# Each layer's weights in nine transfers by columns instead of one

**Profile.** The page is one execution under the profiler, slowest core; times in us unless marked ns, Lnnn a source line. Parts: engine busy times, 40 slices in busy tenths (PEclk is TensorE's granted clock), DMA queues, the critical chain, the costliest instruction groups (busy, mean ns, idle before and its releaser), DMA issues.

```text
span 683.2 us, 18561 instructions; the slowest of 8 cores (670.5 to 683.2 us)
## 1 busy us (share of the span) xinstructions
PE 592.8 (87%) x7573; PEld 395.9 (58%) x7573; DVE 479.1 (70%) x990; ACT 413.5 (61%) x804; POOL 324.7 (48%) x245
## 2 busy tenths in 40 slices
PE   5277989779999998996797999998999999999775
PEld 2043544435666675753575766676676766767564
DVE  3976564487766532639685888887888888889753
ACT  3232124258788942336385777776877777778751
POOL 0334120241211001029477577776777778788702
PEclk9667999999999999999799999999999999999996
DMA  8204100054202000019034227224122622221120
GB/s 238 80 2 158 69 1 1 0 157 133 62 6 59 1 1 1 1 40 254 3 131 97 66 65 227 65 65 184 43 66 65 226 65 66 57 60 45 27 57 12
DMA packets 16644, 50.52 MB, mean 74 GB/s; under 512 B 3568, under 2 KB 4592, under 8 KB 15408
## 3 DMA queue, kind: packets, MB, share of 16 engines
q1 hardware_dynamic: 15840, 34.90, 20.2%
q10 hardware_dynamic: 720, 14.44, 5.8%
HBM read 27.22 MB, written 0.20 MB: 40 GB/s over the span
## 4 chain that ended last, share of the span: by engine, by line
DVE 19%; PE 16%; POOL 9%; issue 7%; ACT 5%; DVEq 0%; ACTq 0%; POOLq 0%
POOL lay_turned L2155 6%; DVE lay_qk L2045 5%; PE banks L1827 4%; DVE lay_qk L2019 4%; POOL lay_rnorm L2172 3%; DVE lay_qk L2039 3%; PE banks L1833 2%; PE banks L1904 2%; DVE lay_hidden L2077 2%; PE banks L1886 2%; ACT L491 2%; ACT lay_raw L1940 1%; DVE lay_max L2109 1%; PE banks L1862 1%; PE banks L1847 1%
## 5 line engine op out<-in xcount | busy, mean ns | idle before, releaser
L1827 PE MATMUL banks<-lay_weights,layers_xT 128*128 128x512 f32 x216 | 110.1, 610 | 3.9 <-ACT lay_raw L1940 1.5
L2172 POOL TENSOR_TENSOR lay_rnorm<-lay_norm,constants_sb 128x16 f32<-128x16 f32 x36 | 106.0, 2945 | 1.5
L2155 POOL TENSOR_TENSOR lay_turned<-lay_raw,lay_table 128x1024 f32<-128x1024 f32 x35 | 84.0, 2403 | 13.3 <-ACT lay_raw L1940 13.3
L115 POOL TENSOR_TENSOR norm_rstd<-norm_veps,constants_sb 128x2 f32<-128x2 f32 x18 | 12.4, 703 | 124.2 <-DVE norm_veps L96 124.2
L491 ACT ACT_TABLE_LOAD x45 | 57.7, 1283 | 6.4 <-issue 2.8
L1940 ACT ACTIVATE lay_raw<-banks 128x512 f32<-128x512 f32 x72 | 42.5, 593 | 14.8 <-PE banks L1827 14.3
L2045 DVE TENSOR_TENSOR lay_qk<-lay_qk,lay_rnorm 128x1024 f32<-128x1024 f32 x36 | 47.4, 1317 | 3.9 <-DVE lay_x_mlp L2067 3.2
L1204 DVE TENSOR_REDUCE att_max<-banks 128x1 f32<-128x384 f32 (+3 forms) x48 | 28.9, 603 | 28.8 <-PE banks L1077 27.4
L1833 PE MATMUL banks<-constants_sb,lay_qk 128*128 128x128 f32 x288 | 42.8, 283 | 6.8 <-DVE lay_qk L2045 6.8
L2019 DVE TENSOR_TENSOR lay_qk<-lay_raw,lay_table 128x1024 f32<-128x1024 f32 x36 | 46.0, 1276 | 0.4 <-ACT lay_raw L1940 0.4
L1075 PE MATMUL banks<-att_keys,att_queries 128*128 128x128 f32 (+3 forms) x128 | 45.5, 457 | 0.9 <-issue 0.9
(11 more groups left out here) (334 smaller groups left out, 1368.1 us busy)
## 6 DMA issues: line engine op xcount, KB each, us to landing
lay_v_blocks<-lay_v SPq DMA_DIRECT2D x132, 130.0 KB, 2.4
lay_weights<-layers ACTq DMA_DIRECT2D x5, 2820.0 KB, 12.1
weights_later_sb<-weights_later SPq DMA_DIRECT2D x1, 3787.5 KB, 14.9
lay_weights<-layers SPq DMA_DIRECT2D x1, 2820.0 KB, 14.4
weights_sb<-weights SPq DMA_DIRECT2D x1, 2636.5 KB, 16.1
att_queries<-att_rotated SPq DMA_DIRECT2D x28, 64.0 KB, 2.0
att_keys<-att_rotated SPq DMA_DIRECT2D x26, 64.0 KB, 2.0
early_sb<-early SPq DMA_DIRECT2D x1, 1592.0 KB, 20.5
```

Of the source, the lines that this page charges most:

```text
L1827: mm = e.matmul(out[:], xT[:, at(n) * P:(at(n) + 1) * P], W(n, "qkv")[:, 512 * c:512 * (c + 1)], start=True, stop=True)
L2155: e.tensor_tensor(halves(lb.part[:, part_of[what]]), halves(lb.raw[:, part_of[what]])[:, :, ::-1], sin.unsqueeze(1).to_broadcast([P, H7, 2 ...
L2172: e.tensor_tensor(lb.rn[:, k, h], lb.norm2[:, k, h], half.to_broadcast([P, H7]), ALU.pow).then_inc(s[f"rnorm_ready_{what}"], 1)
```

**Starting point.**

| | us |
|---|---|
| median of 3 runs | 689.02 (686.63 to 690.59) |
| the profiled execution, its own time | 684.99 |
| span of its slowest core (core 3) | 683.2 |
| spans of the eight cores | 670.5 to 683.2 |
| busy: TensorE / VectorE / ScalarE / GpSimd | 592.8 / 479.1 / 413.5 / 324.7 |
| a weight load, issue to landing (median of 5) | 12.1 |

**Computes.**

```python
DIM, DEPTH, HEADS, DIM_HEAD, WINDOW = 128, 6, 16, 64, 32

def attn_layer(x, Wqkv, qs, ksc, Wo):
    b, n, _ = x.shape
    q, k, v = jnp.split(x @ Wqkv, 3, -1)          # 16 heads of 64
...
    q = l2norm(q) * qs
    k = l2norm(k) * ksc
    q = q * cos * scale + rotate_half(q) * sin * scale
    k = k * cos * inv + rotate_half(k) * sin * inv
    out = local_attention(q, k, v)                # windows of 32
    return out.transpose(0, 2, 1, 3).reshape(b, n, INNER) @ Wo

def ffn_layer(x, g, bln, W1, b1, W2, b2):
    mu = x.mean(-1, keepdims=True)
    var = ((x - mu) ** 2).mean(-1, keepdims=True)
    xn = (x - mu) / jnp.sqrt(var + 1e-05) * g + bln
    a, gate = jnp.split(xn @ W1 + b1, 2, -1)
    return a * jax.nn.gelu(gate, approximate=False) @ W2 + b2

for i in range(DEPTH):
    x = attn_layer(shift_tokens(x), Wqkv[i], q_scale[i], k_scale[i], Wo[i]) + x
    x = ffn_layer(shift_tokens(x), ln_g[i], ln_b[i], W1[i], b1[i], W2[i], b2[i]) + x
```

**Patch.** The load of a layer, issued from ScalarE's queue, becomes nine transfers, one for each ninth of the columns, issued one behind the other. All nine raise the same semaphore by 16, and the waits ask for 16 x 9 for each load. Nothing else changes: the places where the loads are issued, the buffers and the bytes are the same. The load of layer 0 is not touched.

```diff
@@ -1555,6 +1555,7 @@
 TILES = DEPTH * WT
 UNITS7 = TILES * NU
 WEIGHT_BUFFERS = 3
+WEIGHT_PARTS = 9
 NORM_BUFFERS = 4
 TABLE_BUFFERS = 6
 SLOTS = 6
@@ -1760,7 +1761,7 @@
             if layer >= 1:
                 loads = layer // WEIGHT_BUFFERS + (layer % WEIGHT_BUFFERS > 0)
                 if is_news(e, f"weights{layer % WEIGHT_BUFFERS}", loads):
-                    e.wait_ge(s[f"weights{layer % WEIGHT_BUFFERS}"], 16 * loads)
+                    e.wait_ge(s[f"weights{layer % WEIGHT_BUFFERS}"], 16 * WEIGHT_PARTS * loads)
 
         def wait_raw(e, what, n):
 
@@ -1920,7 +1921,9 @@
 
                 if layer >= WEIGHT_BUFFERS:
                     wait_read(e, ("mlp", 0, (layer - WEIGHT_BUFFERS + 1) * WT - 1))
-                e.dma_start(lb.weights[layer % WEIGHT_BUFFERS][:], layers_dram[layer]).then_inc(s[f"weights{layer % WEIGHT_BUFFERS}"], 16)
+                for i in range(WEIGHT_PARTS):
+                    cols = slice(LAYER_WIDTH * i // WEIGHT_PARTS, LAYER_WIDTH * (i + 1) // WEIGHT_PARTS)
+                    e.dma_start(lb.weights[layer % WEIGHT_BUFFERS][:, cols], layers_dram[layer][:, cols]).then_inc(s[f"weights{layer % WEIGHT_BUFFERS}"], 16)
 
             def copy(slot):
                 what, i, n = slot
```

**Outcome.** Slower: a run takes 2.8% more time than it did.

The changed kernel is slower: the ratio of its time to that of the kernel before is 1.028, with a 95% interval of 1.022 to 1.033, so about 708 us where the kernel before took 689.

The account below looks back on a forecast made before the run. It took the layers stage to be bounded by a chain passing between VectorE, GpSimd, TensorE and ScalarE. Sum: 689.0 + 2.7 + 4.5 - 1.0 = 695.2 us, between 689.5 and 700.0 us.

Parts of the forecast that it names:

- the four later loads: Weight loads issued about where the gelu starts: copy of v 1.8 us later, 4.5 us in all reaching the end.
- The start of the stage: Layers stage, first load: eight more issues ahead of the table load and first projection copies add 2.7 us, nothing hiding them.
- The price of an issue: ScalarE's queue: each of a load's nine issues takes about 0.34 us, so the first later load's end at 352.9 us.
- The load with slack: One of the four later loads, where ScalarE was idle ahead of the oT copies: about 0.3 us reaches the end.
- The gaps on TensorE: Gaps of 4.57 and 1.92 us near loads, perhaps instruction fetches queued behind large packets; shorter packets save 1 us.

**Why the prediction was wrong.**

It said 695.2 us, slower, with a range to 700.0; the kernel takes about 708 us. The direction was right, and so was the path: nine issues in place of one hold ScalarE's queue, and the copies behind them come late. The step that failed is the size of the delay behind the four later loads, put at 4.5 us together: it measured 27 us on one core and 20 us on the core that had been the slowest.

**The main cause.** ScalarE's queue is held by the issues, and what stands behind them in its program is on the critical chain. With the nine transfers moved to SyncE's queue, the layers stage of a core fell from 399 to 404 us back to 378 to 383 us (370 to 380 us before the change). With one transfer and eight small ones of 16 bytes a row from ScalarE's queue, it was 399 to 406 us and the kernel took 1.043 times (1.023 to 1.063) the time before. The bytes of the weights are the same in all of these, and the short packets are worth some 2 us: from SyncE's queue nine transfers left 6.6 us (5.2 to 8.4) and one transfer 4.9 us (3.4 to 6.8), against the kernel before. Who issues, and in front of what, makes the loss.

**The start of the stage**, eight more issues with nothing to hide behind, was put at 2.7 us; the time to the next load grew by 2.9 us on core 1, 3.3 us on cores 2 and 3, and 5.4 us on core 0. The near hit is luck: nine issues took 4.62 us in place of 0.38 us on core 1, which is 4.2 us more and not 2.7. What became of it afterwards went by TensorE's clock. On core 1, 1.3 us came back, as matmuls that had taken 0.42 us before took 0.27 us with the later timing; on core 0, 1.3 us were added, as matmuls of the output projection took 0.42 us in place of 0.28. With three transfers a load the three issues put 0.96 us on core 0 and slower matmuls another 1.2 us.

**The four later loads** were put at 4.5 us together: nine issues of 0.34 us, ScalarE's copy of v out of PSUM 1.8 us late, 1.4 us of that reaching the end at three loads and 0.3 us at one. They cost 6.1 to 6.6 us each on core 1 where the next load ends the count, and the last one with the end of the stage 7.8 us: 27 us in all. Three things were missed:

- The price of an issue. The 0.34 us came from an issue that stood alone. In a burst an issue takes 0.45 us, and the last ones of nine take more (the longest of the 45 was 0.83 to 1.72 us by core); and the second is issued 0.65 us behind the first. The chain of waits of core 1 after the change shows the end of one burst:

```profile
352.96 0.45 ACTq L1926
...
353.44 0.45 ACTq L1926
...
353.92 0.61 ACTq L1926
...
354.56 0.78 ACTq L1926
...
355.36 0.69 ACTq L1926
```

  So the queue was free 5.1 us behind the first issue, where 3.1 us had been reckoned, and the copy of v came 4.0 us late in place of 1.8 us. The page "Perfetto Trace Analysis" of the Trainium skill (DMA Instruction — HWDGE) says that a sequencer is free for its next instruction at the end of the profiled interval of a DMA instruction; the trace agrees, as the copy of v starts 0.10 us behind the end of the last issue (356.06 and 356.16 us).

- The clock. TensorE stood idle for 4.04 us ahead of the output projection, whose 16 matmuls then took 3.06 us in place of 2.02, a loss of 1.0 us; at the four later loads of cores 0 to 3 they took 3.06 to 3.75 us. The granted clock was 1.00 from 359.0 to 360.0 us and 0.50 from 360.2 to 363.4 us, the lower of its two levels, 1.2 in place of 2.4 GHz, and a matmul took 0.42 us there in place of 0.275 us. In the kernel before, core 1 kept 1.00 from 331 to 631 us. Busy times of core 1 (us, then busy time and count of PE, PEld, DVE, ACT and POOL, granted clock, DMA share, GB/s), first after the change, then before:

```profile
360.20:363.40 3.20, 3.20 (x17) 3.20 (x16) 0.79 (x2) 0.54 (x2) 0.58 (x2) 0.50 1.02 295
...
331.30:631.00 299.70, 284.41 (x5409) 206.52 (x5407) 255.03 (x424) 239.51 (x410) 234.07 (x160) 1.00 0.34 92
```

- A new meeting of two engines. With the later timing the second part of VectorE's normalize starts just behind the instruction with which GpSimd computes the turned part of k, and takes 2.40 us in place of 0.28 us: 2.1 us more, at each of the four loads on cores 0 to 3. With GpSimd made to wait for the normalize, the slow ones were gone, and on cores 2 and 3 the steps between loads shrank from 62.7 to 64.4 us to 60.7 to 61.5 us. The page "SBUF — State Buffer" of the Trainium skill (Who interferes with whom) says that a VectorE instruction with two SBUF inputs contends with a GpSimd instruction that reads SBUF, and that the order of issue decides which of the two blocks. The trace agrees: both of them are of that kind, GpSimd's began 0.04 us earlier, and the normalize ends 0.07 us behind it.

The sum for the first later load on core 1 is 4.0 + 1.0 + 2.1 = 7.1 us, less the 0.7 us gap of the kernel before on this core, which is gone: 6.4 us, with 6.1 us measured from that load to the next.

**The load with slack.** The prediction took one of the four loads, where ScalarE had been idle ahead of the copies of oT, for nearly free, 0.3 us. On core 3, whose trace it had read, this held: before the change the output projection began 7.92 us behind the issue there and 4.4 us behind it at the other three loads, and after it 8.19 us. The step grew by 1.3 us there. That idle time lay beside a gap of TensorE of 1.92 us. Core 1 had neither, and there the same step grew by 6.6 us. Three transfers by columns show how much slack the other loads have: on core 0 the issues ended before the gelus did, the copy of v was 0.17 us late and the steps stayed at 56.3 to 56.6 us. That is slack for two more issues, not for eight.

**The gaps on TensorE** were taken for fetches of instructions that queue behind the load's large packets, and shorter packets were to shorten them, for 1 us. The first part is borne out. The traces record each packet that fetches 16384 bytes of instructions (the instruction queue q8), and each of the 230 gaps of more than 0.2 us inside the groups of matmuls for the attention scores and for their product with v, in the layers stage of the eight kernels measured here, ended 1.2 to 2.0 us behind the end of such a packet, while the packets start 3.2 us or more apart. So TensorE waits there for its instructions. On core 3 before the change the load's packets ran from 351.85 to 362.64 us; an instruction packet had ended just ahead of them, at 351.67 us, and the next ended only at 367.44 us, inside the gap of 4.57 us. The second part failed. On core 1 the fetch in question ended 13.9 us behind the first issue of the load before the change, and 17.5 us behind it with the nine short transfers; the gap is gone because the 29th scores matmul, which needs it, comes 20.7 us behind the issue. With one long transfer and eight small ones the gaps went as well, 0.31 us the longest in the scores matmuls; with three transfers they stayed, up to 3.92 us; and with the nine short ones from SyncE's queue all gaps came to 9.2 us a core, where they had been 4.5 us before the change.

That the gaps went (4.5 to 0.6 us a core) was worth more than the 1 us reckoned, most of all on the slowest core, and is why the metric grew by 19 us and a typical core by more: the median of the eight cores went from 676.3 us in the profiled execution before to 701.2 us in the fastest one after, 25 us, but the slowest from 683.2 to 703.1 us, 20 us. Before, the slowest core was one that had met a gap of 4.57 us, one of 1.92 us and a slow normalize of 2.44 us.

**What to carry to other kernels.**

Count a DMA issue as work of the engine that issues it: 0.45 us in a burst, and ask what stands behind it in that engine's program. A burst costs next to nothing as long as it ends before the work in front of it (three issues beside 0.9 us of gelus made the next copy 0.17 us late), and what goes beyond lands on what follows (nine issues made it 4.0 us late). Where no work stands in front, as at the start of the stage, it lands there from the first issue on. And a delay on a tight chain is not the whole price: look for the clock that falls in the wait, and for pairs of instructions on VectorE and GpSimd that it brings together. Read more than one core: here the slowest core before the change had gaps and idle time that core 1 had not, and its steps are no measure of the other's.

**What the runs showed of the hardware that was not expected.**

- An issue from ScalarE's queue takes 0.33 us alone, about 0.45 us in a burst and more late in one (0.61, 0.78 and 0.69 us for the last three of nine), and 0.44 us whether it describes 16 rows or 128. With SyncE as the issuer the median in a burst was the same, 0.44 us, and a single issue took 0.58 us.
- Cutting a load by rows, 16 partitions in each transfer, takes 15.5% of the DMA engines' time in place of 5.8% for the same bytes, spreads the packets of a load over 24 to 27 us in place of 8 to 13 us, and goes with gaps of up to 10.6 us between TensorE's matmuls. The kernel took 745.8 us.
- A small VectorE instruction that starts 0.04 us behind a large GpSimd one took 2.40 us in place of 0.28 us.
- TensorE can run out of instructions in the middle of a group of matmuls: each of 230 gaps, 0.2 to 10.6 us long, ended 1.2 to 2.0 us behind the end of a 16384-byte instruction packet. With a load cut by rows in flight, the fetch behind it began 25.1 us after the load's first issue on core 1; before the change it began 12.3 us after the issue on that core.
